# Weights and inputs laid out by partition in DRAM, and twenty matmuls of a zero tile at the start of TensorE's program

## The chip, the cores and the metric

The program runs on all eight cores of one Trainium2 chip. Every core does the same work on its own four sequences of the batch, with its own copy of all weights in DRAM, and no core waits for another. The metric is the device time of the slowest core in microseconds (us). In this text PE is TensorE, DVE is VectorE, ACT is ScalarE, POOL is GpSimd, and SP is the engine whose queue issues nearly all DMA transfers.

## The reference

Two layers, each an attention block and a feed-forward block, on x of 32 sequences of 64 tokens with 256 features:

```python
x = x + L0_xattn(layernorm(x), ctx, wq, wk, wv, wo, wk_ctx, wv_ctx, ...)  # 16 query heads, 4 key heads, rms norm, rope
x = x + L0_ffn(layernorm(x), factors, bias)                              # x @ sum of 8 factors / sqrt(8) + bias
x = x + L1_xattn(layernorm(x), ctx, itok, W_kvc, W_dq, W_uq, ...)        # attention on compressed keys and queries
x = x + L1_ffn(layernorm(x), ln1_w, ..., W_in_base, W_up_base, W_down)   # 16 small heads modulate a gated MLP
```

In the first attention block, `q = x @ wq` (256 by 2048), `k = x @ wk` and `v = x @ wv` (256 by 512 each), and the same for the context with `wk_ctx` and `wv_ctx`; q and k are normalized by head and rotated, a softmax over 64 context keys and 64 causal own keys follows, and `out @ wo` (2048 by 256) closes it. This is the part that runs while the first transfers land.

## The kernel before, in words

Each core has 256 tokens, in two tiles of 128. The five engines run programs written out by hand; each engine works strictly in the order of its own program, and semaphores say when an instruction may go. So the order of everything around the change is the order of the calls at the end of each engine's block.

SP issues the loads in one fixed order: x, the context (`cT`), `wk_ctx` (`wkc`), `wk` (`wks_raw`), a table (`first`), the first quarter of `wq`, `wv_ctx` (`wvc`), `wv` (`wvs_raw`), three more quarters of `wq`, four quarters of `wo`, then small tables (`key_w`, `wkvc`, `late`, `wqr`, bias, segment numbers). After them it waits until the seventh projected chunk is done (`chunk_ready` at `KEYS_END`) and only then issues the large weights of the second layer, `mla_q` and `mla_v`, which go into the place of the first layer's key weights. The eight factors, `mod_w`, the gate and up weights (`wg_raw`), `wb` and `wd_raw` follow under waits of their own.

The weights stand in DRAM as the reference has them, row by row. A tile of 256 by 512 is read into 128 partitions with two rows for each partition, so each partition takes two separate runs of 512 numbers (`weights`, L271 to L272); a quarter of `wq` takes two runs of 512 numbers out of rows of 2048 (L281), a quarter of `wo` four runs of 256 (L290), x and the context two runs of 256.

TensorE begins with the transposition of normalized x, two tiles (`transpose_x`, L1344). Then come the projections: `project(j)` for twelve chunks in the order of `CHUNKS`, where a chunk is one tile of 128 tokens times 512 columns of a weight. Chunk 0 is the context's keys in plain fp32 (L1289), chunk 1 the own keys and chunks 2 to 4 the first queries, each as three matmuls of a high and a low part (`matmul3`, L111 to L113). `values(0)` and `values(1)` (L1309) multiply the context with `wvc`.

Weights that go through `matmul3` are split on their arrival: ACT writes the high part (`key_high`, `query_high`, `value_high`, L517), DVE the low one (`key_low`, `query_low`, `value_low`, L938). ACT's order is: x's two tiles, `key_high`, `query_high(0)`, the squares of chunks 0 and 1, `value_high`, `query_high(1)`. DVE splits the third and fourth quarter of `wq` whole (`query_high` on DVE, L955). From the squares follow a mean (DVE, L945), a power (POOL, L351), the norm (DVE, L968) and the rotation (DVE, then POOL, L359) of each chunk.

`modT` is a tile of 128 by 256 that DVE clears at its start (L901), signalled by `halves_done`; it is first used for its own purpose in the last block. `s_ps` is the PSUM bank of the scores and is first written by `values(0)`.

Of the kernel before, what the change touches and what calls it, by code (L numbers as in the profile page):

```python
# [28 lines left out]
TOK = SPC * SEQ  # L29
# [86 lines left out]
def program(nc, dram):  # L116
    with ExitStack() as ctx:  # L117
# [3 lines left out]
        s = {n: ctx.enter_context(nc.semaphore(n)) for n in SEMAPHORES}  # L121
# [35 lines left out]
        fac = sb("fac", [P, 2, CK, D])  # L157
# [110 lines left out]

        @block.sync
        def _(sp):  # L270
            def weights(dst, src, sem):  # L271
                sp.dma_start(dst, dram[src].rearrange("(c p) n -> p c n", p=P)).then_inc(sem, 16)  # L272

            sp.dma_start(xres[:], dram["x"].rearrange("(t p) d -> p t d", p=P)).then_inc(s["x_in"], 16)
            weights(cT[:], "ctxT", s["ctx_in"])
            weights(wkc[:], "wk_ctx", s["ctx_in"])
            weights(wks_raw[:], "wk", s["ks_in"])
            sp.dma_start(first[:], dram["first"]).then_inc(s["tables_in"], 16)

            def query_weights(g):  # L280
                sp.dma_start(wq_raw[:, g], dram["wq"][:, g * QW:(g + 1) * QW].rearrange("(c p) n -> p c n", p=P)  # L281
                             ).then_inc(s[f"wq_in{g}"], 16)

            query_weights(0)
            weights(wvc[:], "wv_ctx", s["vc_in"])
            weights(wvs_raw[:], "wv", s["vs_in"])
            for g in range(1, G):
                query_weights(g)
            for g in range(G):
                sp.dma_start(wo[:, g * HPG:(g + 1) * HPG],  # L290
                             dram["wo"][g * QW:(g + 1) * QW, :].rearrange("(h p) n -> p h n", p=P)).then_inc(s[f"wo_in{g}"], 16)
            sp.dma_start(key_w[:], dram["key_w"]).then_inc(s["late_in"], 16)
            weights(wkv[:, :, 0:KC], "wkvc", s["late_in"])
            sp.dma_start(late[:], dram["late"]).then_inc(s["late_in"], 16)
            sp.dma_start(wqr_raw[:], dram["wqr"].rearrange("k (h r) -> k h r", h=H)).then_inc(s["wqr_in"], 16)
            sp.dma_start(bias[:], dram["ffn_bias"].partition_broadcast(P)).then_inc(s["seg_in"], 16)
            sp.dma_start(seg_i[:], dram["seg"]).then_inc(s["seg_in"], 16)

            sp.wait_ge(s["chunk_ready"], KEYS_END)
            sp.wait_ge(s["v_ready"], 4)  # L300
            sp.dma_start(mla_q[:], dram["mla_q"]).then_inc(s["mla_q_in"], 16)
            sp.dma_start(mla_v[:], dram["mla_v"]).then_inc(s["mla_v_in"], 16)
            for r in range(RANK):
                if r >= 2:

                    sp.wait_ge(s["fadd_done"], max(1, r - 2))
                dst = fsum[:] if r == 0 else fac[:, r % 2]
                sp.dma_start(dst, dram["factors"][r].rearrange("(c p) n -> p c n", p=P)).then_inc(s[f"fac_in{r % 2}"], 16)
# [11 lines left out]
            sp.dma_start(wd_raw[:], dram["w_downT"].rearrange("(f p) n -> p f n", p=P)).then_inc(s["wd_in"], 16)  # L320
# [956 lines left out]

        @block.tensor
        def _(pe):
            def project(j):  # L1280

                kind, t, g = CHUNKS[j]
# [378 lines left out]
            def down(m):  # L1661
# [203 lines left out]
def layout(inputs):  # L1865

    a = {}
    for n in ("wq", "wk", "wv", "wo", "wk_ctx", "wv_ctx"):
        a[n] = inputs["L0_xattn_" + n]
    a["factors"], a["ffn_bias"] = inputs["L0_ffn_factors"], inputs["L0_ffn_bias"]  # L1870
    w = {n: np.asarray(inputs["L1_xattn_W_" + n]) for n in ("kvc", "dq", "uq", "qr", "uk", "kr", "uv", "o")}
# [10 lines left out]
    a.update(ident=c["ident"],  # L1882
             first=np.concatenate([c["masks"], c["cos_t"], c["sin_t"]] + [np.tile(w, (P, 1)) for w in nw] + [nw[1][:, None]], 1),
             late=np.concatenate([late[n] for n in LATE], 1),
             key_w=np.concatenate([w["kvc"].T, w["kr"]], 1), wkvc=w["kvc"], wqr=w["qr"],
             mla_q=np.concatenate([by_partition(w["uq"].T), by_partition(w["uk"].T)], 1),
             mla_v=np.concatenate([by_partition(w["uv"].T), by_partition(w["o"])], 1),
             mod_w=np.concatenate([by_partition(x) for x in (f["Wq"].T, f["Wk"].T, f["Wo"], f["Wv"])], 1),
             wb=f["B"], w_inT=f["W_in_base"].T, w_upT=f["W_up_base"].T, w_downT=f["W_down"].T)
# [16 lines left out]
```

## Time and profile before

| what | us |
|---|---|
| median of 3 runs (178.2 to 179.89) | 178.21 |
| the profiled execution's own time | 178.04 |
| its span, first to last instruction of its slowest core | 176.2 |
| spans of the eight cores | 172.6 to 176.2 |
| PE busy | 151.2 (86%) |
| DVE, ACT, POOL busy | 104.3, 98.8, 90.1 |

The page is that of core 6, the slowest. What lies around its span is 178.04 - 176.2 = 1.84 us. Times within a core count from that core's own first instruction, and a row of the trace's timeline says when a group of instructions began, how long it took, and in brackets how long its engine was idle before it and what ended the idle time. A row of a table by stage gives, for each engine, busy us and the count of instructions, then the clock that was granted to TensorE (1.00 is 2.4 GHz), the mean busy share of the 16 DMA engines and the GB/s that they moved.

### The profile page before, as it was taken

What the parts mean: (1) busy time and instruction counts of PE and PEld (TensorE: products, weight loads), DVE (VectorE), ACT (ScalarE), POOL (GpSimd) and SP (SyncE); (2) the same over time, 40 slices, a digit from 0 to 9 for tenths busy, and PEclk for the clock granted to TensorE, in tenths of its full rate; (3) what the DMA queues carried; (4) which work ended last, traced back from release to release, by engine and by line L of the source; (5) the groups of instructions that cost most, each with busy time, mean ns of one, the idle gap of its engine ahead of it and who ended that gap; (6) DMA issues with size and microseconds to landing.
All of it is one profiled execution on the core that took longest, in us unless ns stands there. A gap on an engine that the chain in (4) does not pass through costs nothing. (4 is left out here: it accounts for less than half of the span.)

```text
span 176.2 us, 3262 instructions; the slowest of 8 cores (172.6 to 176.2 us)
## 1 busy us (share of the span) xinstructions
PE 151.2 (86%) x1090; PEld 116.4 (66%) x1090; DVE 104.3 (59%) x230; ACT 98.8 (56%) x309; POOL 90.1 (51%) x96
## 2 busy tenths in 40 slices
PE   0376977797998999999989986998999989978993
PEld 0123554484986976999868754776877767766892
DVE  1634679899679654525415479149656532869760
ACT  2126593799597588566426673444772467336320
POOL 1243346765798939777406997549443560052000
PEclk9999999999999999999999999999999999999999
DMA  5799999319982111249854000000000000000010
GB/s 153 207 241 265 326 304 254 100 33 372 279 331 87 55 45 59 60 138 306 334 118 165 4 2 0 4 2 0 4 0 0 4 0 0 4 0 0 0 33 32
DMA packets 10608, 19.03 MB, mean 108 GB/s; under 512 B 1040, under 2 KB 7376, under 8 KB 10208
## 3 DMA queue, kind: packets, MB, share of 16 engines
q1 hardware_dynamic: 10448, 18.76, 34.5%
q8 instruction: 9, 0.15, 0.3%
q10 hardware_dynamic: 144, 0.07, 0.1%
q14 instruction: 7, 0.06, 0.1%
HBM read 18.56 MB, written 0.26 MB: 107 GB/s over the span
## 5 line engine op out<-in xcount | busy, mean ns | idle before, releaser
L372 POOL TENSOR_TENSOR prob<-prob,s_inv 128x512 f32<-128x512 f32 x16 | 17.1, 1066 | 22.2 <-DVE s_inv L1012 19.6
L351 POOL TENSOR_TENSOR rs<-ms,minus_half 128x4 f32<-128x4 f32 x12 | 14.1, 1178 | 10.5 <-DVE ms L945 10.0
L359 POOL TENSOR_TENSOR qr<-qc,qs 128x512 f32<-128x512 f32 x10 | 12.7, 1269 | 6.9 <-DVE qs L979 6.9
L615 ACT ACTIVATE probT<-t_ps 128x512 f32<-128x512 f32 x16 | 9.5, 596 | 11.0 <-PE t_ps L1371 10.9
L1397 PE MATMUL out_ps<-wo,att 128*128 128x256 f32 x64 | 15.2, 381 | 0.0
L566 ACT ACTIVATE sq<-q_ps 128x128 f32<-128x128 f32 x48 | 12.6, 283 | 3.9 <-PE q_ps L113 3.5
L1397 PEld LDWEIGHTS out_ps<-wo,att 128*128 128x128 f32 x64 | 11.5, 190 | 1.6 <-issue 0.4
L602 ACT ACTIVATE prob<-s_ps,s_bias 128x128 f32<-128x128 f32 x32 | 11.3, 376 | 1.2 <-DVE s_bias L987 1.1
L396 POOL TENSOR_TENSOR qf<-qc,qs 128x256 f32<-128x256 f32 x8 | 6.0, 752 | 10.8 <-DVE qs L1070 10.8
L1371 PE MATMUL t_ps<-ident,prob 128*128 128x128 f32 x64 | 9.9, 277 | 1.9 <-POOL prob L372 1.9
L566 ACT ACTIVATION_READ_ACCUMULATOR sq<-q_ps 128x1 f32 x48 | 10.3, 215 | 0.0
L415 POOL TENSOR_TENSOR wg_lo<-wg_raw,wg_hi 128x512 fp32r<-128x512 f32 x8 | 10.2, 1271 | 0.0
L977 DVE TENSOR_TENSOR qc<-qn,cos_w 128x512 f32<-128x512 f32 x10 | 9.3, 932 | 0.9 <-POOL qr L359 0.9
L379 POOL TENSOR_TENSOR fsum<-fsum,fac 128x512 f32<-128x512 f32 x7 | 9.0, 1285 | 1.7 <-DMA fac<-in_factors 1.7
L1371 PEld LDWEIGHTS t_ps<-ident,prob 128*128 128x128 f32 x64 | 7.4, 140 | 3.6 <-POOL prob L372 2.3
L968 DVE TENSOR_TENSOR qn<-q_ps,rs 128x512 f32<-128x512 f32 x12 | 8.2, 685 | 2.5 <-POOL rs L351 1.5
L111 PE MATMUL q_ps<-wq_hi,xT_lo 128*128 128x512 f32 x16 | 7.4, 462 | 2.5 <-DVE wq_lo L938 1.4
L609 ACT ACTIVATE prob<-sq 128x512 f32<-128x512 f32 x8 | 5.0, 631 | 7.0 <-DVE sq L1004 6.9
L1358 PE MATMUL s_ps<-keysT,qT 128*128 128x128 f32 x64 | 8.5, 276 | 0.2 <-ACT prob L602 0.2
L1358 PEld LDWEIGHTS s_ps<-keysT,qT 128*128 128x128 f32 x64 | 8.1, 191 | 0.7 <-issue 0.4
L1010 DVE TENSOR_REDUCE s_sum<-prob 128x8 f32<-128x512 f32 x8 | 5.5, 685 | 5.0 <-ACT prob L609 5.0
L1383 PE MATMUL o_ps<-probT,vals 128*128 128x256 f32 x32 | 8.4, 385 | 0.0
(244 smaller groups left out, 427.8 us busy)
## 6 DMA issues: line engine op xcount, KB each, us to landing
mla_v<-in_mla_v SPq DMA_DIRECT2D x1, 2560.0 KB, 15.0
wq_raw<-in_wq SPq DMA_DIRECT2D x4, 512.0 KB, 15.0
wo<-in_wo SPq DMA_DIRECT2D x4, 512.0 KB, 16.3
fac<-in_factors SPq DMA_DIRECT2D x7, 256.0 KB, 2.7
mla_q<-in_mla_q SPq DMA_DIRECT2D x1, 1280.0 KB, 7.1
mod_w<-in_mod_w SPq DMA_DIRECT2D x1, 1024.0 KB, 8.3
wg_raw<-in_w_upT SPq DMA_DIRECT2D x1, 1024.0 KB, 10.3
wg_raw<-in_w_inT SPq DMA_DIRECT2D x1, 1024.0 KB, 12.4
```

The lines of the kernel that those rows point to most:

```text
L351: pool.tensor_tensor(rs[:, j % 2], ms[:, j % 2], minus_half[:, 0:G], ALU.pow).then_inc(s["rs_done"], 1)
L359: pool.tensor_tensor(qr[:, n % 2], qc[:], qs[:], ALU.add).then_inc(s["radd_done"], 1)
L372: pool.tensor_tensor(p, p, along(s_inv[:, v % 2, 0:blocks], 2, 512 // blocks), ALU.mult).then_inc(s["pn_done"], 1)
L379: pool.tensor_tensor(fsum[:], fsum[:], fac[:, r % 2], ALU.add).then_inc(s["fadd_done"], 1)
L415: pool.tensor_tensor(wg_lo[:, row, cols], wg_raw[:, row, cols], wg_hi[:, row, cols].bitcast(F32), ALU.subtract).then_inc(s["wglo_done"], 1)
L566: last = act.activation(sq[:, g], q_ps[j % 2][:, g * HD:(g + 1) * HD], ACT.Square, accum_out=ss[:, j % 2, g:g + 1])
L602: last = act.activation(prob[:, b, k * P:(k + 1) * P], s_ps[:, k * P:(k + 1) * P], ACT.Exp, bias=s_bias[:, b, k:k + 1], accum_out=s_sum[:, ...
L615: act.activation(probT[:, v % 2], t_ps[:], ACT.Copy).then_inc(s["pt_done"], 1)
L977: dve.tensor_tensor(qc[:], qn[:, j % 2], along(cos_w[:, k], 1, G), ALU.mult)
L1358: pe.matmul(s_ps[:, k * P:(k + 1) * P], qT[:, b, q, 2 * h:2 * h + 2].rearrange("p h t -> p (h t)"), keysT[:, SPT * t + q, g], start=k == 0 ...
L1371: last = pe.transpose(t_ps[:, k * P:(k + 1) * P], prob[:, v % 2, k * P:(k + 1) * P], ident[:])
L1397: last = pe.matmul(out_ps[:, t * D:(t + 1) * D], att0[:, u % 2, h], wo[:, g * HPG + h], start=g == 0 and h == 0, stop=g == G - 1 and h == ...
```

## The change

Three things. First, every array that was read with several runs per partition is laid out on the host so that a partition's data is one run: `by_partition` is applied to x, the context, `wk`, `wv`, `wk_ctx`, `wv_ctx`, the four quarters of `wq` and of `wo`, the eight factors, `wkvc`, `w_in`, `w_up` and `w_down`. Second, SP's loads of them read [128, n] arrays as they stand (`rows`). Third, TensorE gets `fill`: 16 matmuls of the zero tile `modT` with itself into `s_ps` ahead of x's transposition, after a wait for `halves_done`, and 4 behind it. Order, semaphores and sizes of all transfers stay.

```diff
+            def rows(dst, src, sem):
+                sp.dma_start(dst.rearrange("p c n -> p (c n)"), src).then_inc(sem, 16)
             def weights(dst, src, sem):
-                sp.dma_start(dst, dram[src].rearrange("(c p) n -> p c n", p=P)).then_inc(sem, 16)
-            sp.dma_start(xres[:], dram["x"].rearrange("(t p) d -> p t d", p=P)).then_inc(s["x_in"], 16)
+                rows(dst, dram[src], sem)
+            weights(xres[:], "x", s["x_in"])
...
             def query_weights(g):
-                sp.dma_start(wq_raw[:, g], dram["wq"][:, g * QW:(g + 1) * QW].rearrange("(c p) n -> p c n", p=P)
-                             ).then_inc(s[f"wq_in{g}"], 16)
+                rows(wq_raw[:, g], dram["wq"][g], s[f"wq_in{g}"])
...
-                             dram["wo"][g * QW:(g + 1) * QW, :].rearrange("(h p) n -> p h n", p=P)).then_inc(s[f"wo_in{g}"], 16)
+                rows(wo[:, g * HPG:(g + 1) * HPG], dram["wo"][g], s[f"wo_in{g}"])
...
+            def fill(n):
+                for _ in range(n):
+                    pe.matmul(s_ps[:, 0:TOK], modT[:, 0:P], modT[:], start=True, stop=True, skip_group_check=True)
...
+            pe.wait_ge(s["halves_done"], 1)
+            fill(16)
             transpose_x(0, 0)
             transpose_x(0, 1)
+            fill(4)
             project(0)
...
+        a[n] = by_partition(x0[n])
+    a["wq"] = np.stack([by_partition(x0["wq"][:, g * QW:(g + 1) * QW]) for g in range(G)])
+    a["wo"] = np.stack([by_partition(x0["wo"][g * QW:(g + 1) * QW]) for g in range(G)])
...
+    return [dict(shared, in_x=np.ascontiguousarray(by_partition(x[k])), in_ctxT=np.ascontiguousarray(by_partition(ctx[k].T)),
```

The head of TensorE's program, as one piece of the difference between the two kernels (a row is a line, an operation, what it writes and reads, and its shape):

```order
-L1344 MATMUL n_ps<-ident,xn 128x128 x2
-L1344 MATMUL out_ps<-ident,xn 128x128 x2
-L1289 MATMUL q_ps<-wkc,cT 128x512 x2
+L1279 UNCONDITIONAL_BRANCH
+L1284 MATMUL s_ps<-modT 128x256 x16
+L1350 MATMUL n_ps<-ident,xn 128x128 x2
+L1350 MATMUL out_ps<-ident,xn 128x128 x2
+L1284 MATMUL s_ps<-modT 128x256 x4
+L1295 MATMUL q_ps<-wkc,cT 128x512 x2
```

The sixteen and the four multiplications stand around the transposition of x; nothing else of TensorE's program moved.

The head of SP's queue before; a shape of 128x2x512 is two runs of 512 numbers for each of 128 partitions:

```order
L274 DMA xres<-in_x 128x2x256
L272 DMA cT<-in_ctxT 128x2x256
L272 DMA wkc<-in_wk_ctx 128x2x512
L272 DMA wks_raw<-in_wk 128x2x512
L278 DMA first<-in_first 128x705
L281 DMA wq_raw<-in_wq 128x2x512
L272 DMA wvc<-in_wv_ctx 128x2x512
L272 DMA wvs_raw<-in_wv 128x2x512
L281 DMA wq_raw<-in_wq 128x2x512 x3
L290 DMA wo<-in_wo 128x4x256 x4
```

The same place of SP's queue in the changed kernel:

```order
L273 DMA xres<-in_x 128x512
L273 DMA cT<-in_ctxT 128x512
L273 DMA wkc<-in_wk_ctx 128x1024
L273 DMA wks_raw<-in_wk 128x1024
L282 DMA first<-in_first 128x705
L273 DMA wq_raw<-in_wq 128x1024
L273 DMA wvc<-in_wv_ctx 128x1024
L273 DMA wvs_raw<-in_wv 128x1024
L273 DMA wq_raw<-in_wq 128x1024 x3
L273 DMA wo<-in_wo 128x1024 x4
```

The transfers stand in the same order with the same bytes; each partition's part is now one run in place of two or four.

## Rows read from the trace of the kernel before

**Rows 1.** All cores: span and mean granted TensorE clock of each.

```profile
core 0: 172.6 us, clock 1.000
...
core 3: 173.1 us, clock 1.000
...
core 6: 176.2 us, clock 0.998
core 7: 174.1 us, clock 0.990
```

**Rows 2.** Chain that ended last, core 6, its first piece: start, length, what.

```profile
121.41 0.32 DVE xn L922
```

**Rows 3.** Timeline of SP's queue, core 6: start, length, instruction.

```profile
36.67 0.33 SPq L301 DMA_DIRECT2D mla_q<-in_mla_q  x1
```

**Rows 4.** Timeline of SP's queue, core 0.

```profile
32.99 0.33 SPq L301 DMA_DIRECT2D mla_q<-in_mla_q  x1
```

**Rows 5.** Timeline, core 6: the first weights and who waits for them.

```profile
4.02 0.43 DVE L916 BATCH_NORM_STATS2 bst<-xres 128x6 f32<-128x256 f32 x1 [2.85 <-DMA xres<-in_x]
...
8.75 3.43 PE L1289 MATMUL q_ps<-wkc,cT 128*128 128x512 f32 x4 [1.08 <-DMA wkc<-in_wk_ctx]
...
13.14 0.47 PE L111 MATMUL q_ps<-wks_hi,xT_lo 128*128 128x512 f32 x1 [0.96 <-DVE wks_lo L938]
...
20.82 1.06 ACT L517 ACTIVATE wq_hi<-wq_raw 128x1024 fp32r<-128x1024 f32 x1 [1.50 <-DMA wq_raw<-in_wq]
...
25.72 1.28 DVE L955 CAST wq_hi<-wq_raw 128x1024 fp32r<-128x1024 f32 x2
```

**Rows 6.** Timeline, core 0: the same splits of wq.

```profile
12.05 1.06 ACT L517 ACTIVATE wq_hi<-wq_raw 128x1024 fp32r<-128x1024 f32 x1 [1.06 <-DMA wq_raw<-in_wq]
...
16.48 1.06 ACT L517 ACTIVATE wq_hi<-wq_raw 128x1024 fp32r<-128x1024 f32 x1
...
22.03 1.28 DVE L955 CAST wq_hi<-wq_raw 128x1024 fp32r<-128x1024 f32 x2
```

**Rows 7.** By stage, core 6: engines, then granted clock, DMA share, GB/s.

```profile
8.00:12.00 4.00, 3.25 (x4) 1.18 (x4) 0.89 (x2) 1.15 (x2) 0.55 (x2) 1.00 0.96 247
12.00:16.00 4.00, 1.80 (x7) 1.05 (x6) 2.22 (x5) 1.38 (x5) 2.44 (x5) 1.00 0.95 253
16.00:20.00 4.00, 3.66 (x9) 1.78 (x10) 2.51 (x5) 2.90 (x15) 2.03 (x2) 1.00 0.98 317
...
40.00:44.00 4.00, 3.12 (x14) 1.80 (x12) 3.81 (x11) 3.88 (x20) 2.23 (x2) 1.00 1.08 376
```

**Rows 8.** By stage, core 7.

```profile
8.00:12.00 4.00, 3.21 (x6) 1.09 (x4) 1.27 (x3) 1.44 (x2) 0.93 (x2) 1.00 1.03 373
...
36.00:40.00 4.00, 3.31 (x15) 2.27 (x15) 4.00 (x10) 3.91 (x19) 2.12 (x3) 1.00 1.05 420
40.00:44.00 4.00, 3.99 (x36) 3.42 (x35) 2.96 (x6) 3.08 (x18) 3.86 (x4) 1.00 0.98 369
```

**Rows 9.** Timeline, core 6: the tile of zeros, x's transposition, a later fp32 projection.

```profile
0.90 0.27 DVE L901 MEMSET modT<- 128x256 f32 x1
...
6.16 0.66 PE L1344 MATMUL n_ps<-ident,xn 128*128 128x128 f32 x2 [6.16 <-DVE xn L922]
...
31.11 1.98 PE L1289 MATMUL q_ps<-wkc,cT 128*128 128x512 f32 x4 [0.65 <-DVE qn L968]
```

**Rows 10.** Chain of core 6, last block: one fp32r matmul of 256 columns.

```profile
166.34 0.12 PE out_ps L111
```

**Rows 11.** Timeline, core 6: the table late, and the norm that runs beside it.

```profile
33.85 0.66 PE L1406 MATMUL n_ps<-key_w 64*128 64x64 f32 x4 [0.76 <-DMA late<-in_late]
...
34.23 0.69 DVE L968 TENSOR_TENSOR qn<-q_ps,rs 128x512 f32<-128x512 f32 x1 [0.24 <-POOL rs L351]
```

**Rows 12.** By stage, core 7, in the last block.

```profile
153.00:156.00 3.00, 2.62 (x9) 2.24 (x10) 2.05 (x5) 2.01 (x4) 1.93 (x3) 0.60 0.00 0
```

**Rows 13.** The page's part on the span in slices: DMA packets of core 6.

```profile
DMA packets 10608, 19.03 MB, mean 108 GB/s; under 512 B 1040, under 2 KB 7376, under 8 KB 10208
```

More of the change, by code:

```diff
@@ L289, in _ @@
             for g in range(G):
-                sp.dma_start(wo[:, g * HPG:(g + 1) * HPG],
-                             dram["wo"][g * QW:(g + 1) * QW, :].rearrange("(h p) n -> p h n", p=P)).then_inc(s[f"wo_in{g}"], 16)
+                rows(wo[:, g * HPG:(g + 1) * HPG], dram["wo"][g], s[f"wo_in{g}"])
             sp.dma_start(key_w[:], dram["key_w"]).then_inc(s["late_in"], 16)
-            weights(wkv[:, :, 0:KC], "wkvc", s["late_in"])
+            sp.dma_start(wkv[:, :, 0:KC], dram["wkvc"].rearrange("p (c n) -> p c n", c=CK)).then_inc(s["late_in"], 16)
             sp.dma_start(late[:], dram["late"]).then_inc(s["late_in"], 16)
@@ L306, in _ @@
                     sp.wait_ge(s["fadd_done"], max(1, r - 2))
-                dst = fsum[:] if r == 0 else fac[:, r % 2]
-                sp.dma_start(dst, dram["factors"][r].rearrange("(c p) n -> p c n", p=P)).then_inc(s[f"fac_in{r % 2}"], 16)
+                rows(fsum[:] if r == 0 else fac[:, r % 2], dram["factors"][r], s[f"fac_in{r % 2}"])
             sp.wait_ge(s["job_ready"], 9)
@@ L318, in _ @@
                 sp.dma_start(wb[32 * k:32 * k + RA, :], dram["wb"]).then_inc(s["wb_in"], 16)
-            sp.dma_start(wd_raw[:], dram["w_downT"].rearrange("(f p) n -> p f n", p=P)).then_inc(s["wd_in"], 16)
+            weights(wd_raw[:], "w_downT", s["wd_in"])
             for t in range(TT):
@@ L1867, in layout @@
     a = {}
[L1868 to L1871, printed above, removed]
     def by_partition(x):
         return x.reshape(-1, P, x.shape[1]).transpose(1, 0, 2).reshape(P, -1)
+    x0 = {n: np.asarray(inputs["L0_xattn_" + n]) for n in ("wq", "wk", "wv", "wo", "wk_ctx", "wv_ctx")}
+    for n in ("wk", "wv", "wk_ctx", "wv_ctx"):
+        a[n] = by_partition(x0[n])
+    a["wq"] = np.stack([by_partition(x0["wq"][:, g * QW:(g + 1) * QW]) for g in range(G)])
+    a["wo"] = np.stack([by_partition(x0["wo"][g * QW:(g + 1) * QW]) for g in range(G)])
+    a["factors"], a["ffn_bias"] = np.stack([by_partition(x) for x in np.asarray(inputs["L0_ffn_factors"])]), inputs["L0_ffn_bias"]
+    w = {n: np.asarray(inputs["L1_xattn_W_" + n]) for n in ("kvc", "dq", "uq", "qr", "uk", "kr", "uv", "o")}
     f = {n: np.asarray(inputs["L1_ffn_" + n]) for n in ("ln1_w", "ln2_w", "Wq", "Wk", "Wv", "Wo", "A", "B", "W_in_base", "W_up_base", "W_down")}
@@ L1884, in layout @@
              late=np.concatenate([late[n] for n in LATE], 1),
-             key_w=np.concatenate([w["kvc"].T, w["kr"]], 1), wkvc=w["kvc"], wqr=w["qr"],
+             key_w=np.concatenate([w["kvc"].T, w["kr"]], 1), wkvc=by_partition(w["kvc"]), wqr=w["qr"],
              mla_q=np.concatenate([by_partition(w["uq"].T), by_partition(w["uk"].T)], 1),
@@ L1888, in layout @@
              mod_w=np.concatenate([by_partition(x) for x in (f["Wq"].T, f["Wk"].T, f["Wo"], f["Wv"])], 1),
-             wb=f["B"], w_inT=f["W_in_base"].T, w_upT=f["W_up_base"].T, w_downT=f["W_down"].T)
+             wb=f["B"], w_inT=by_partition(f["W_in_base"].T), w_upT=by_partition(f["W_up_base"].T),
+             w_downT=by_partition(f["W_down"].T))
     shared = {"in_" + k: np.ascontiguousarray(v) for k, v in a.items()}
```

1 line of the change is left out of this document (removed).

## The prediction

> **What bounds the kernel now.** I read the cores first. Core 6 sets the time with 176.2 us, and cores 1, 2 and 4 read like it, while cores 0 and 3 need 172.6 and 173.1 and core 7, with core 5 like it, needs 174.1 [rows 1]. Eight cores with the same program fall into two groups, so the first question is where the late group loses its 3.6 us.
>
> The chain that ended last does not say: its first piece stands at 121.41 us [rows 2], long after the loads. So I compared one fixed event on a late and an early core. SP issues `mla_q` when the seventh chunk is projected: at 36.67 us on core 6 [rows 3] and at 32.99 on core 0 [rows 4]. The difference is 3.68 us, and the spans differ by 176.2 - 172.6 = 3.6. All of the loss is there by 37 us, and from there the two cores run in step. **What the first 37 us gain or lose reaches the end almost in full**, which makes this stage the one to price.
>
> Inside it the late core waits for transfers. On core 6 x has landed at 4.02 us, PE waits 1.08 us for `wkc` until 8.75, 0.96 for the split `wk` until 13.14, and ACT waits 1.50 us for the second quarter of `wq` until 20.82 [rows 5]. Core 0 begins that same split at 16.48 without having waited for the transfer; its last wait for `wq` was 1.06 us, ended at 12.05 [rows 6]. The next big piece, DVE's split of the third and fourth quarters, begins at 25.72 on core 6 and at 22.03 on core 0 [rows 5, 6]: 3.69 us apart, the final difference already. So the landing of the second `wq` quarter on the late cores is the event that carries the time: 4.34 us later than on core 0, of which 3.69 remain after the order of ACT and DVE has taken its part.
>
> The tables by stage show why. From 8 to 20 us the DMA engines of core 6 are busy for 0.95 to 0.98 of the time but move only 247, 253 and 317 GB/s, 272 in the mean [rows 7]. Core 7, with the same transfers, moves 373 from 8 to 12 us [rows 8]. Of each two neighbours, 0 and 1, 2 and 3, 4 and 5, 6 and 7, one is early and one late, which looks as if the two drew on one supply: together 247 + 373 = 620 GB/s. Later, with the long runs of `mla_q` and `mla_v` (10 and 20 KB per partition by their sizes), the same two cores move 376 and 369 in their stretches of 40 to 44 us [rows 7, 8]: equal shares, and 745 together. The two cores' clocks start apart by an unknown bit, so the sums are rough.
>
> **The change part by part, layout.** Bytes and order stay. `wk`, `wv`, their context twins and the quarters of `wq` go from two runs of 2 KB per partition to one of 4 KB, x and the context from 1 KB to 2 KB, `wo` from four runs of 1 KB to one of 4 KB. No row has a 4 KB run under this contention, so the price is bounded. Below: no gain, 272 GB/s stays. Above: half of 745, so 372 GB/s. I take half of the present sum, 620 / 2 = 310 GB/s, equal shares as the long runs have them but no larger sum: the new runs of 4 KB are nearer to the present 2 KB than to 10 and 20 KB. From x's landing at 4.02 to the second `wq` quarter at 20.82 the late core needs 16.8 us [rows 5]; at 310 in place of 272 this shrinks by 16.8 x (1 - 272/310) = **2.1 us**. At 372 it would be 4.5, but the split of the last quarters can't begin earlier than the compute allows, which core 0 shows at 22.03: the gain is cut at 3.69.
>
> The Trainium skill says on the page "HBM Reference" (Specifications) that the two cores of a domain share some 716 GB/s and get about 358 each when both stream. The sum of 745 in the long runs agrees within the roughness of the two clocks, and the 620 lies below it; at 358, as an estimate, the term would be 16.8 x (1 - 272/358) = 4.0 us, cut at 3.69 as above.
>
> After that landing the path is compute, with one more transfer beside it: the table `late`, for which PE waits 0.76 us until 33.85 on core 6, while the norm that the seventh chunk needs runs from 34.23 for 0.69 us [rows 11]. PE's work behind `late` and that norm end together, so `late` must come earlier by the same 2.1 us. It lies behind `wo`, whose runs grow fourfold, so I cost it at nothing. If it didn't move, up to 2.1 us of the gain would end in this wait.
>
> The factors, gate, up and down weights load later with the same rule. Cores 0 and 6 run in step from 37 us on though their transfers meet different traffic, so I cost these at nothing; the equal ends are the cover.
>
> **The change, the zero matmuls.** An fp32 projection of a chunk takes 3.43 us at 8.75 but 1.98 at 31.11 on the same line [rows 5, 9]: the first runs at half speed, 1.2 against 2.4 GHz, though the granted clock reads 1.00 there [rows 7]. The Trainium skill, page "TensorE: Matmul & The Clock Gate" (Part 1), holds that the halved clock is the default and that activity lifts it; the two durations agree.
>
> One fp32r matmul of 256 columns takes 0.12 us at full speed [rows 10], so 0.24 at half. Sixteen cost 1.9 to 3.8 us from the end of the clearing at 0.90 + 0.27 = 1.17 [rows 9], and are over by 5.0 at the latest. Their cover is PE's wait for x until 6.16; with it gone they would hold x back by their whole length. The four behind the transposition cost 0.5 to 1.0 us, and PE is idle for 1.08 us before 8.75 [rows 5]. Even if `wkc` came earlier and they lay bare, chunk 0 ends at 8.75 + 3.43 = 12.18, and chunk 1 waits for `wk` until 13.14 [rows 5]: 0.96 us of slack. What they can give is 3.43 - 1.98 = 1.45 us for chunk 0, before a wait that ends later. While `wk`'s landing bounds chunk 1 this is worth **nothing**; it would be spent only if `wk` came over 0.96 us earlier.
>
> **Sum.** 178.04 for the profiled execution, minus 2.1, plus nothing: **175.9 us**. That execution lies 0.17 us below the median, 178.21.
>
> **The rivals.**
> *The late cores catch up in full.* The supply grows with the runs, both cores near 372. Speaking for it: 745 in the long runs. Against: 4 KB is not 10. 178.04 - 3.6 = 174.4; if the early cores' own wait for `wq`, 1.06 us [rows 6], goes too and the clock no longer holds chunk 0, 173.4.
> *The layout does not matter.* What limits the late core is the supply shared with its neighbour and not the runs: DMA engines are busy at 0.95 with only 247 GB/s, so transfers take long for another reason than their count. Then 178.0.
> *The neighbour takes the gain*, the case on the other side. Core 7 moves 420 GB/s with long runs [rows 8]. If 4 KB runs let it go at 420 while the sum stays 620, core 6 keeps 200; from 8 to 16 us it moved 2.0 MB at 250, for which it would need 10 us, 2 us more: 180.0. It decides at a sum of 420 + 250 = 670: above it the late core gains anyway. Against it: the equal 376 and 369.
> *The clock falls on the slowest core.* On core 7 the granted clock is 0.60 from 153 to 156 us [rows 12], and cores 7 and 5, clock 0.990, end 1.0 to 1.5 us behind cores 0 and 3 [rows 1]. Today these are early cores, so it costs nothing. With all cores near 174.1 such a fall adds up to 1.2 us to the forecast: 177.1. The fills leave that place as it is.
>
> **How the numbers follow.** My forecast, equal shares and 175.9, has 0.42; the clock's fall on top of it 0.12; the full catching up 0.13; no effect 0.21; the neighbour's gain 0.12. A measurement of this kernel tells about 1%, 1.8 us, from no change. Faster by more (below 176.4) are the first and third case, 0.55; within it the second and fourth, 0.33; slower the last, 0.12. The range reaches from 173.4, the end of the full catching up, to 178.8, past no effect; it leaves out the last case and a little more. For the forecast's own case it is 174.9 to 176.4.
>
> **What would show it.** Right: SP issues `mla_q` on the slowest core near 34.6 us in place of 36.67; the second `wq` quarter lands near 18.7 on the late cores; their rates from 8 to 20 us are near 310 GB/s and the two groups of cores draw together; the packets fall from 10608 [rows 13] by some 5,000 (`wo` alone loses 3 x 128 in each of 4 transfers, the factors 128 in each of 8, `w_down` 7 x 128). The fills end before x is there, chunk 0 takes less than 3.43 us, and the wait of chunk 1 for `wk` stays. Wrong: late cores still near 250 GB/s with half the packets (layout does not matter), one core near 400 and its neighbour near 200 (neighbour), a longer wait for `late`, or a second stretch at half clock before 20 us.

## The result, and the profile after

| what | before | after |
|---|---|---|
| median, six executions of each on one chip (us) | 178.92 (178.20 to 179.89) | 176.86 (175.97 to 177.24) |
| the profiled execution | 178.04 | 177.04 |
| its span | 176.2, core 6 | 175.2, core 5 |
| spans of the eight cores | 172.6 to 176.2 | 173.0 to 175.2 |
| DMA packets | 10608 | 5616 |

The ratio is 0.9881 with a 95% interval of 0.9842 to 0.9920: 1.2% faster, 2.06 us between the medians. The forecast was 175.9 us, and 176.86 is 0.96 above it. Ratios leave out the few executions in which one die or both ran some per cent longer at a lower clock; medians count them.

All cores of the changed kernel, with the span and the mean granted TensorE clock:

```profile
core 0: 173.4 us, clock 1.000
core 1: 173.5 us, clock 0.990
core 2: 173.8 us, clock 1.000
core 3: 173.7 us, clock 1.000
core 4: 174.8 us, clock 0.980
core 5: 175.2 us, clock 0.980
core 6: 174.6 us, clock 0.990
core 7: 173.0 us, clock 0.988
```

The early and the late group of [rows 1] are gone. Cores 1, 2, 4 and 6 no longer stand together; the slowest are now 4, 5 and 6, and each of them has a clock below 1. The event that carried the difference before, SP's issue of `mla_q`, has drawn together. Timeline of SP's queue, core 0, then core 3 (the latest of the eight), then core 6 with the small table `key_w` ahead of it:

```profile
34.30 0.33 SPq L303 DMA_DIRECT2D mla_q<-in_mla_q  x1
```

```profile
34.58 0.33 SPq L303 DMA_DIRECT2D mla_q<-in_mla_q  x1
```

```profile
10.18 0.76 SPq L294 DMA_DIRECT2D key_w<-in_key_w  x1
...
34.46 0.33 SPq L303 DMA_DIRECT2D mla_q<-in_mla_q  x1
```

Core 6 issues it 36.67 - 34.46 = 2.21 us earlier than in [rows 3], core 0 34.30 - 32.99 = 1.31 us later than in [rows 4]. The latest of all eight moves from 36.72 (core 2) to 34.58. Timeline of core 6, the rows that answer to [rows 5] and [rows 9]:

```profile
1.22 3.78 PE L1284 MATMUL s_ps<-modT 128*128 128x256 f32 x16 [1.22 <-DVE modT L902]
...
3.76 0.43 DVE L917 BATCH_NORM_STATS2 bst<-xres 128x6 f32<-128x256 f32 x1 [2.59 <-DMA xres<-in_x]
...
7.07 1.20 PE L1284 MATMUL s_ps<-modT 128*128 128x256 f32 x4
9.04 3.78 PE L1295 MATMUL q_ps<-wkc,cT 128*128 128x512 f32 x4 [0.77 <-DMA wkc<-in_wk_ctx]
12.61 0.76 PE L111 MATMUL q_ps<-wks_hi,xT_lo 128*128 128x512 f32 x1
...
18.09 1.06 ACT L518 ACTIVATE wq_hi<-wq_raw 128x1024 fp32r<-128x1024 f32 x1 [0.15 <-DMA wq_raw<-in_wq]
...
23.51 1.28 DVE L956 CAST wq_hi<-wq_raw 128x1024 fp32r<-128x1024 f32 x2
...
30.82 0.66 PE L1412 MATMUL n_ps<-key_w 64*128 64x64 f32 x4
```

The second quarter of `wq` is split at 18.09 in place of 20.82, the third and fourth at 23.51 in place of 25.72. PE no longer waits for `late`. The sixteen zero matmuls take 3.78 us, 0.236 each, and end at 5.00; chunk 0 still takes 3.78.

By stage, core 6 and core 7 (the last three columns are granted clock, DMA share, GB/s):

```profile
8.00:12.00 4.00, 3.23 (x6) 1.17 (x4) 1.06 (x2) 1.06 (x1) 0.38 (x1) 1.00 0.95 307
12.00:16.00 4.00, 3.49 (x9) 1.93 (x9) 2.69 (x6) 2.52 (x13) 2.47 (x7) 1.00 0.98 324
16.00:20.00 4.00, 4.00 (x13) 2.16 (x12) 2.88 (x5) 3.66 (x10) 1.89 (x2) 1.00 1.02 342
```

```profile
8.00:12.00 4.00, 3.30 (x4) 1.17 (x4) 1.08 (x2) 1.06 (x1) 0.60 (x1) 0.57 0.97 313
12.00:16.00 4.00, 2.90 (x10) 1.72 (x10) 2.74 (x6) 2.69 (x14) 2.68 (x7) 1.00 0.98 317
```

From 8 to 12 us the pair moves 307 + 313 = 620 GB/s, where it was 247 + 373 = 620 in [rows 7, 8]: the same sum, in halves. The other pairs read likewise (303 to 319 GB/s on every core).

From 16 to 20 us the sum is not the same. Here core 6 before has 317 GB/s [rows 7]. Core 7 in that stage, before and then after:

```profile
16.00:20.00 4.00, 3.75 (x16) 2.27 (x14) 3.76 (x5) 3.79 (x6) 1.18 (x2) 1.00 0.91 236
```

```profile
16.00:20.00 4.00, 4.00 (x14) 2.25 (x14) 3.27 (x5) 3.77 (x10) 1.72 (x2) 1.00 0.99 337
```

The pair moves 317 + 236 = 553 GB/s before and 342 + 337 = 679 after; over the four pairs it is 456 to 553 against 679 to 700. So the change divides the rate evenly, and in this last stage it also raises it.

The new slowest cores lose their time late. By stage, core 5, in the last block, and its timeline there:

```profile
152.00:154.00 2.00, 1.27 (x32) 0.99 (x32) 1.50 (x3) 0.12 (x1) 0.85 (x1) 1.00 0.00 0
154.00:156.00 2.00, 1.75 (x7) 1.56 (x8) 1.27 (x3) 1.14 (x3) 1.43 (x2) 0.64 0.00 0
156.00:158.00 2.00, 2.00 (x6) 1.40 (x5) 1.75 (x4) 1.07 (x3) 1.04 (x1) 0.50 0.00 0
```

```profile
154.25 0.85 PE L1377 MATMUL t_ps<-ident,prob 128*128 128x128 f32 x4 [0.91 <-POOL prob L373]
154.75 1.20 PE L1654 MATMUL q_ps<-wb,modT 128*128 128x512 f32 x2
155.75 0.63 PE L111 MATMUL n_ps<-wg_hi,xT_lo 128*128 128x512 f32 x1
```

Timeline of core 1, same work, without the fall:

```profile
154.11 0.66 PE L1377 MATMUL t_ps<-ident,prob 128*128 128x128 f32 x4 [0.91 <-POOL prob L373]
154.52 0.71 PE L1654 MATMUL q_ps<-wb,modT 128*128 128x512 f32 x2
155.07 0.40 PE L111 MATMUL n_ps<-wg_hi,xT_lo 128*128 128x512 f32 x1
```

Cores 4, 5 and 6 fall to half clock there, the other five don't; cores 1 and 7 owe their 0.990 and 0.988 to the start, where both read 0.57 from 8 to 12 us. Core 5 issues `mla_q` at 34.12 and core 2 at 33.95, 0.17 apart; they end 1.4 us apart. The difference, 1.2 us, is the fall.

### The profile page after: what moved, and what is told of

It reads as the page before. It is cut to its first block and busy times, and to the rows that moved or that the text cites. A ratio compares the mean times of both kernels' runs of the same rounds, so it can differ in the third digit from the quotient of the medians.

```text
span 175.2 us, 3302 instructions; the slowest of 8 cores (173.0 to 175.2 us)
## 1 busy us (share of the span) xinstructions
PE 156.3 (89%) x1110; PEld 121.4 (69%) x1110; DVE 104.9 (60%) x230; ACT 99.2 (57%) x309; POOL 90.1 (51%) x96
## 2 busy tenths in 40 slices
DMA packets 5616, 19.03 MB, mean 109 GB/s; under 512 B 1040, under 2 KB 1744, under 8 KB 4832
## 5 line engine op out<-in xcount | busy, mean ns | idle before, releaser
L1069 DVE TENSOR_TENSOR qc<-q_ps,late 128x256 f32<-128x256 f32 x8 | 3.4, 421 | 8.5 <-ACT qf L679 8.5
```

## The experiments

The first question was which part of the change carries the gain, the second why the shares of two neighbours become equal, the third what sets the time now. "Neighbours" are the pairs 0 and 1, 2 and 3, 4 and 5, 6 and 7. The last three columns come from SP's row for `mla_q`, read on all eight cores of each profile: the mean, the latest, and the mean difference between the neighbours of a pair. A profile is one execution; the ratio compares executions on one chip and is the measure of the time. Differences of half a us and less in the mean of `mla_q` are not resolved: runs 1, 7 and 12 have the same program up to there and read 34.49, 34.54 and 35.02.

| kernel | median, us | ratio to before (95%) | mean | latest | apart |
|---|---|---|---|---|---|
| before | 178.92 | | 34.92 | 36.72 | 2.91 |
| changed | 176.86 | 0.9881 (0.9842 to 0.9920) | 34.24 | 34.58 | 0.42 |
| 1 layout, no fills | 177.03 | 0.9922 (0.9892 to 0.9952) | 34.49 | 34.69 | 0.12 |
| 2 fills alone | 179.12 | 1.0020 (0.9990 to 1.0051) | 35.73 | 38.69 | 2.64 |
| 3 first weights' layout | 176.90 | 0.9905 (0.9868 to 0.9943) | 34.49 | 35.36 | 0.53 |
| 4 later arrays' layout | 179.61 | 1.0023 (0.9979 to 1.0067) | 35.66 | 38.84 | 2.21 |
| 5 gaps, runs of 2 KB | 178.08 | 0.9962 (0.9931 to 0.9994) | 35.59 | 36.53 | 0.72 |
| 6 wq alone | 177.24 | 0.9936 (0.9897 to 0.9975) | 35.11 | 35.86 | 0.32 |
| 7 six matmuls near 153.5 us | 176.35 | 0.9878 (0.9824 to 0.9932) | 34.54 | 35.23 | 0.41 |
| 8 the same, `first` later | 176.70 | 0.9890 (0.9855 to 0.9925) | 34.99 | 35.83 | 0.80 |
| 9 wq in four arrays | 177.53 | 0.9899 (0.9849 to 0.9949) | 35.63 | 37.10 | 0.31 |
| 10 wq interleaved | 177.85 | 0.9922 (0.9886 to 0.9958) | 35.07 | 36.97 | 1.85 |
| 11 changed, again | 177.03 | 0.9859 (0.9815 to 0.9903) | 34.60 | 35.14 | 0.23 |
| 12 six matmuls, again | 176.53 | 0.9831 (0.9784 to 0.9878) | 35.02 | 35.59 | 0.37 |

Runs 1 to 4, 5 to 8 and 9 to 12 each had one chip; the kernel before had a median of 178.52, 179.02 and 179.24 there.

**1. Layout without the fills.**

```diff
-            pe.wait_ge(s["halves_done"], 1)
-            fill(16)
             transpose_x(0, 0)
             transpose_x(0, 1)
-            fill(4)
             project(0)
```

> The changed kernel without its twenty zero matmuls, all arrays by partition. Theory (the first weights' longer runs even out the shares of two neighbouring cores, and the fills are worth nothing): the same time as the changed kernel within 0.5 us, so a ratio to the kernel before near 0.988; mla_q issued between 33.9 and 34.7 us on all cores; 310 to 325 GB/s on both cores of a pair from 8 to 16 us. Rival, the fills carry part of the gain: 0.5 us or more slower than the changed kernel, and chunk 0 longer. Rival, the fills do harm (the clock rises for them, then falls back until 11 us): 0.3 to 0.5 us faster.

177.03 us, beside 176.86 and, in run 11, 177.03 with the fills. The latest `mla_q` is at 34.69. From 8 to 16 us the cores move 278 to 323 GB/s, lower at places than I expected, but two neighbours differ by 28 at most. The layout carries the gain.

**2. The fills without the layout**, the opposite edit on the kernel before.

> The kernel before with the twenty zero matmuls alone. Theory: no change, a ratio of 1.00 within 0.4%, with mla_q still issued near 33 us on one core of each pair and near 36.5 on the other; the fills end by 5.0 us before x is there. Rival, the fills carry part of the gain: up to 1.45 us, a ratio of 0.992.

The ratio is 1.002 and the interval holds 1: no change. The neighbours are apart as before, now with cores 0, 2, 5 and 7 late and not 1, 2, 4 and 6. So which one of a pair is late is no property of the core.

**3. By partition only what is loaded first.** Against the kernel of run 1:

```diff
-                rows(wo[:, g * HPG:(g + 1) * HPG], dram["wo"][g], s[f"wo_in{g}"])
+                sp.dma_start(wo[:, g * HPG:(g + 1) * HPG],
+                             dram["wo"][g * QW:(g + 1) * QW, :].rearrange("(h p) n -> p h n", p=P)).then_inc(s[f"wo_in{g}"], 16)
...
-                rows(fsum[:] if r == 0 else fac[:, r % 2], dram["factors"][r], s[f"fac_in{r % 2}"])
+                dst = fsum[:] if r == 0 else fac[:, r % 2]
+                sp.dma_start(dst, dram["factors"][r].rearrange("(c p) n -> p c n", p=P)).then_inc(s[f"fac_in{r % 2}"], 16)
```

> By partition are only x, the context, wk_ctx, wk, wq, wv_ctx and wv; wo, wkvc, the factors, gate, up and down weights are read as before; no fills. Theory: the whole gain, a ratio near 0.988, mla_q at 33.9 to 34.7 us on all cores; the wait of PE for the table late may stay, since wo still has runs of 1 KB ahead of it, and would give back at most 0.8 us. Rival, the later arrays carry the gain (wo's 512 short runs for each SP issue hold the queue): a ratio near 1.00.

The whole gain is there. The wait for `late` is back on five of the eight cores; timeline of core 3, which has the longest:

```profile
31.56 0.66 PE L1417 MATMUL n_ps<-key_w 64*128 64x64 f32 x4 [1.21 <-DMA late<-in_late]
```

That core issues `mla_q` at 34.23, no later than the others, so even 1.21 us of this wait lay beside other work.

**4. By partition only what is loaded later.**

```diff
-            weights(xres[:], "x", s["x_in"])
-            weights(cT[:], "ctxT", s["ctx_in"])
+            sp.dma_start(xres[:], dram["x"].rearrange("(t p) d -> p t d", p=P)).then_inc(s["x_in"], 16)
+            weights_rows(cT[:], "ctxT", s["ctx_in"])
...
-                rows(wq_raw[:, g], dram["wq"][g], s[f"wq_in{g}"])
+                sp.dma_start(wq_raw[:, g], dram["wq"][:, g * QW:(g + 1) * QW].rearrange("(c p) n -> p c n", p=P)
+                             ).then_inc(s[f"wq_in{g}"], 16)
```

> The complement: by partition are only wo, wkvc, the factors, gate, up and down weights; x and the first weights are read as before; no fills. Theory: no change, a ratio of 1.00 within 0.4%, late cores at 247 to 253 GB/s from 8 to 16 us, mla_q near 36.5 us there. Rival: a ratio near 0.988.

No change, and unequal shares: 252 against 342 GB/s on cores 0 and 1 from 8 to 12 us. In this execution both cores of the pair 4 and 5 were late, 228 and 248, with `mla_q` at 38.84 and 37.82. This run and run 3 settle that the first weights carry the gain and the later arrays nothing measurable.

**5. Runs of 2 KB that lie together.** The first weights keep the new layout, but with 64 unused numbers between the two halves of each partition, so that a partition is read in two runs again:

```diff
+            def pieces(dst, src, sem):
+                sp.dma_start(dst, src.rearrange("p (c n) -> p c n", c=CK)[:, :, 0:QW]).then_inc(sem, 16)
...
-                rows(wq_raw[:, g], dram["wq"][g], s[f"wq_in{g}"])
+                pieces(wq_raw[:, g], dram["wq"][g], s[f"wq_in{g}"])
...
+    def gapped(x):
+        return np.pad(x.reshape(-1, P, x.shape[1]).transpose(1, 0, 2), ((0, 0), (0, 0), (0, 64))).reshape(P, -1)
```

> As the changed kernel without fills, but wk_ctx, wk, the quarters of wq, wv_ctx and wv have a gap of 256 bytes in DRAM between the two halves of each partition, so that each partition is read in two runs of 2 KB again, which now lie next to each other in DRAM. Theory (the length of a run, a packet, sets how two neighbours share): unequal shares come back, near 250 and 370 GB/s from 8 to 16 us, mla_q near 36.5 us on the late cores, a ratio of 1.00. Rival (the places in DRAM matter: the two runs of a partition stood 256 KB or more apart, with steps of 2 or 8 KB between partitions): equal shares stay, a ratio near 0.99, mla_q near 34.4 us everywhere.

My theory fell in part here. The shares are equal with runs of 2 KB. By stage, core 6, and below it core 7:

```profile
8.00:12.00 4.00, 3.03 (x4) 1.18 (x4) 0.20 (x1) 0.78 (x1) 0.00 (x0) 1.00 0.99 280
```

```profile
8.00:12.00 4.00, 3.12 (x5) 1.18 (x4) 0.55 (x3) 1.44 (x2) 0.00 (x0) 1.00 1.00 292
```

But the rival's ratio didn't come either. `mla_q` is 1.10 us later in the mean than in run 1 (35.59 against 34.49; run 7, on the same chip as this run, has 34.54), and the ratio, 0.9962, gives back half of run 1's gain. In the mean over the cores the rates are 288, 305 and 327 GB/s from 8, 12 and 16 us, where run 1 has 300, 310 and 344. What is missing up to 18.2 us is some 4 x 12 + 4 x 5 + 2.2 x 17 = 105 KB, 0.35 us at 300 GB/s. So the lower rate explains a third of the 1.10 us; the rest stays open. A run's length thus seems to count for the landing; it does not decide how neighbours share.

**6. wq alone by partition**, all else as before.

```diff
-                sp.dma_start(wq_raw[:, g], dram["wq"][:, g * QW:(g + 1) * QW].rearrange("(c p) n -> p c n", p=P)
-                             ).then_inc(s[f"wq_in{g}"], 16)
+                sp.dma_start(wq_raw[:, g].rearrange("p c n -> p (c n)"), dram["wq"][g]).then_inc(s[f"wq_in{g}"], 16)
```

> The kernel before with the four quarters of wq alone laid out by partition. Theory (all first weights with 2 KB runs hold their core back): part of the gain; wq is half of the first weights' bytes up to the second quarter, but stands behind them, so mla_q lies between 34.4 and 36.5 us on the late cores and the ratio between 0.990 and 1.00. Rival (wq's step of 8 KB between rows is the cause): the whole gain, a ratio near 0.99 and mla_q near 34.4 us on all cores. Rival (the shares are settled by the loads ahead of wq): no gain, 1.00.

Neighbours are 0.32 us apart in the mean: equal shares from this one array. The mean, 35.11, lies 0.6 above that of run 1, where the others have long runs as well, but only 0.1 above that of run 12, which loads the same way as run 1. The ratio is 0.9936, inside the theory's range; the equal shares are what the rival with the 8 KB step had forecast.

**9. wq in four arrays, row by row.** From runs 5 and 6 I took a new theory: in the kernel before, neighbouring partitions read `wq` with a step of 8 KB, of which 2 KB are wanted, and this step is what lets one neighbour get ahead. Against the kernel before:

```diff
-                sp.dma_start(wq_raw[:, g], dram["wq"][:, g * QW:(g + 1) * QW].rearrange("(c p) n -> p c n", p=P)
+                sp.dma_start(wq_raw[:, g], dram["wq"][g].rearrange("(c p) n -> p c n", p=P)
...
+    a["wq"] = np.stack([np.asarray(a["wq"])[:, g * QW:(g + 1) * QW] for g in range(G)])
```

> The kernel before, but the four quarters of wq lie in DRAM as four arrays of 256 by 512 each, row by row like wk. Each partition is still read in two runs of 2 KB, 256 KB apart; only the step from a partition's run to its neighbour's falls from 8 to 2 KB. Theory (after the runs with wq alone and with gaps: the 8 KB step is what lets one neighbour get ahead, not the length of a run): equal shares near 300 GB/s from 8 to 16 us on both cores of a pair, mla_q within 1 us on all cores, near 35 us, a ratio near 0.995. Rival (the two runs of a partition must lie together): unequal shares as before, 250 and 370 GB/s, mla_q 2.5 us apart, a ratio of 1.00.

The instructions and the 10608 packets are those of the kernel before. The step changed, and with it the distance between the two runs of one partition, which the expectation overlooks: 256 KB here, 1 MB before. By stage, core 0, then core 1:

```profile
8.00:12.00 4.00, 3.62 (x6) 1.42 (x6) 0.85 (x2) 1.42 (x3) 0.00 (x0) 1.00 0.97 291
12.00:16.00 4.00, 2.32 (x8) 1.34 (x8) 2.87 (x5) 2.04 (x9) 3.03 (x6) 1.00 0.96 331
```

```profile
8.00:12.00 4.00, 3.99 (x6) 1.38 (x6) 1.67 (x3) 1.57 (x3) 0.54 (x1) 1.00 1.00 289
12.00:16.00 4.00, 1.99 (x7) 1.34 (x8) 2.00 (x5) 1.75 (x8) 2.27 (x6) 1.00 0.99 328
```

The shares are equal in every pair, the neighbours 0.31 us apart in the mean, and the ratio is 0.9899. One part of the expectation missed: `mla_q` was not within 1 us on all cores but from 34.71 to 37.10, since cores 2 and 3 both came late. Pairs differ from each other; the two of a pair hardly do.

**10. Runs of 4 KB with a step of 16 KB.** The counterpart: the kernel of run 1, with the quarters of `wq` interleaved.

```diff
-                rows(wq_raw[:, g], dram["wq"][g], s[f"wq_in{g}"])
+                rows(wq_raw[:, g], dram["wq"][:, g * CK * QW:(g + 1) * CK * QW], s[f"wq_in{g}"])
...
-    a["wq"] = np.stack([by_partition(x0["wq"][:, g * QW:(g + 1) * QW]) for g in range(G)])
+    a["wq"] = np.concatenate([by_partition(x0["wq"][:, g * QW:(g + 1) * QW]) for g in range(G)], 1)
```

> The changed kernel without fills, but wq's four quarters interleaved in DRAM: each partition's quarter is one run of 4 KB, and the step from a partition to the next is 16 KB. Theory (the step): unequal shares come back although the runs are 4 KB and the packets as few as in the changed kernel; mla_q 2 us or more apart between neighbours, a ratio near 1.00. Rival (the length of a run is enough): equal shares, mla_q near 34.4 us on all, a ratio near 0.99.

By stage, core 6, then core 7:

```profile
8.00:12.00 4.00, 2.85 (x4) 0.98 (x4) 1.50 (x2) 1.29 (x2) 0.70 (x1) 1.00 0.98 368
12.00:16.00 4.00, 3.69 (x11) 2.11 (x12) 2.60 (x7) 3.35 (x18) 3.89 (x7) 1.00 1.04 289
```

```profile
8.00:12.00 4.00, 2.98 (x5) 0.79 (x5) 1.88 (x3) 1.06 (x1) 0.63 (x1) 1.00 0.95 217
12.00:16.00 4.00, 1.59 (x7) 1.01 (x7) 1.09 (x4) 1.48 (x6) 1.63 (x6) 1.00 0.97 270
```

Unequal shares are back in all four pairs from 8 to 12 us (237 and 342, 241 and 364, 359 and 247, 368 and 217), with run 1's instructions and its few packets. They last shorter than before, where core 6 still had 253 against 372 from 12 to 16 us. The price is smaller too: 177.85 us beside 177.03 of the changed kernel on this chip, not the 179.24 of before. The theory's "ratio near 1.00" missed. Each partition has only one run here, so the distance between two runs of a partition is not needed for unequal shares. Runs 9 and 10 show that the places of `wq`'s pieces in DRAM make the shares unequal; whether it is the step itself or the 2 MB over which a quarter is then spread, in place of 512 KB, they don't tell apart. That the longer runs let the late core recover is argued, not shown. In time the two runs can't be told apart (0.9899 and 0.9922, with overlapping intervals), so how the 2 us divide between equal shares and longer runs stays open. The latest `mla_q`, 36.97 on core 0, may not be all due to the transfers: the granted clock there is 0.50 from 16 to 20 us.

The trace of the kernel before shows the same cause from another side: the shares part where `wq` begins. Core 6, then core 7, in single microseconds:

```profile
8.00:9.00 1.00, 0.25 (x1) 0.25 (x2) 0.42 (x1) 0.09 (x1) 0.00 (x0) 1.00 0.88 315
11.00:12.00 1.00, 1.00 (x2) 0.00 (x0) 0.47 (x1) 0.50 (x1) 0.55 (x2) 1.00 0.97 166
```

```profile
8.00:9.00 1.00, 0.99 (x3) 0.50 (x2) 0.57 (x2) 0.39 (x1) 0.00 (x0) 1.00 1.05 293
11.00:12.00 1.00, 0.22 (x1) 0.00 (x0) 0.57 (x1) 0.39 (x1) 0.93 (x2) 1.00 1.04 404
```

Up to 10 us both have moved nearly the same, 1.95 and 1.98 MB, and what is issued ahead of `wq`'s first quarter (the first five loads and `ident`) comes to 2.0 MB.

The Trainium skill, page "DMA: Bandwidth & Descriptors" (Latency and other measured facts), reports that copies slow down where the step between the rows of neighbouring partitions in DRAM is a large power of two, measured from 512 KiB to 8 MiB, and advises to lay tiles out contiguously. The direction agrees with runs 9 and 10. At 8 and 16 KB the trace shows two things: from 8 to 12 us the sum of cores 6 and 7 hardly moves (620 GB/s before and after, 585 in run 10) and its division does; and while the quarters of `wq` are read later, the sum falls too. From 16 to 20 us that pair moves 553 GB/s before and 669 in run 9, where only `wq` lies otherwise; from 12 to 16 us it moves 559 in run 10 and 639 in run 1.

**7 and 12. Six multiplications in a wait of the last block.** The kernel of run 1, with PE's wait of 0.9 us for the probabilities filled:

```diff
+            def hold(n):
+                for t in range(TT):
+                    pe.wait_ge(of("ha_done", t), 1)
+                    pe.wait_ge(of("xlo_done", t), 2)
+                for _ in range(n):
+                    pe.matmul(n_ps[:, 0:TOK], xT_hi[:, 0, 0], wg_hi[:, 0, 0:TOK], start=True, stop=True, skip_group_check=True)
...
             scores3(3)
+            hold(6)
             transpose_probs(14)
```

> The changed kernel without fills, and with six multiplications of 256 columns on TensorE in its wait of 0.9 us for the probabilities in the last block, near 153.5 us; their result isn't used. Theory (that wait lets the granted clock fall on some cores, which then set the time): no granted clock under 0.95 from 154 to 158 us on any core, spans of 173.0 to 174.0, some 0.5 to 1.2 us faster than without. Rival (the fall has another cause, for example the load of the whole chip): some cores still show 0.5 to 0.7 there and the time stays near 176.9 us.

> The changed kernel without fills and with the six multiplications in the wait near 153.5 us, once more. Theory (they keep the granted clock up there): no core below 0.95 from 152 to 160 us, and a time 0.3 to 0.8 us below that of the changed kernel beside it. Rival (the earlier profiles showed no fall by luck): falls on one to three cores, the same time.

Timeline of core 5 in run 12; what follows the six begins without a wait:

```profile
152.18 1.43 PE L1601 MATMUL s_ps<-kd,qm 64*64 64x64 f32 x32
153.54 0.98 PE L1287 MATMUL n_ps<-wg_hi,xT_hi 128*128 128x256 f32 x6
154.53 0.66 PE L1380 MATMUL t_ps<-ident,prob 128*128 128x128 f32 x4
```

From the scores' start to the transposition it takes 2.35 us, as in core 5 of the changed kernel (151.91 to 154.25): they delay nothing. In the three profiles with the six (runs 7, 8 and 12) no core of 24 falls below 0.95 from 152 to 160 us. In the eleven other profiles, the changed kernel's and that of before among them, 15 of 88 do. Without the six and without fills, in the fourteen executions compared in runs 1 and 3, the slowest core has a mean clock of 0.989 or 0.990; in eight of the nine compared in runs 7 and 12 it has 0.999 or 1.000. (The changed kernel's own 0.971 to 0.990 on the slowest core is no fair measure, since its fills go with a low clock at the start.) So the fall goes with this wait, though five of eight cores of the changed kernel have the same 0.91 us of waiting and no fall. The spans miss the 173.0 to 174.0 expected: 173.2 to 174.5 in run 7. The times are 0.51 below the changed kernel's first median, 176.86, on another chip, and 0.50 below its second, 177.03 (runs 12 and 11, one chip), but the intervals of the ratios overlap: this version is at least as fast, and half a microsecond was seen twice without being resolved.

**8. The table `first` behind the first quarter of wq**, on the kernel of run 7; its readers move back with it.

```diff
-            sp.dma_start(first[:], dram["first"]).then_inc(s["tables_in"], 16)
...
             query_weights(0)
+            sp.dma_start(first[:], dram["first"]).then_inc(s["tables_in"], 16)
...
-            masks()
             query_low(0)
             mean_squares(0)
+            masks()
             mean_squares(1)
```

> The kernel with the six multiplications, and the table first (352.5 KB) issued behind the first quarter of wq; DVE's masks and GpSimd's rope tables, which read it, come after the mean squares of chunk 0 and the powers of chunk 1. The first quarter's split would begin 1.1 us earlier (352.5 KB at some 310 GB/s), near 12.6 us. Theory (from 8 to 16 us the landings carry the time): mla_q 0.4 to 1.0 us earlier, near 33.6 us, the whole as much faster. Rival (from 15 us on TensorE's own work carries it, wv_ctx lands as before): no change.

Timeline of ACT, core 2:

```profile
10.78 1.06 ACT L518 ACTIVATE wq_hi<-wq_raw 128x1024 fp32r<-128x1024 f32 x1 [0.23 <-DMA wq_raw<-in_wq]
18.30 1.06 ACT L518 ACTIVATE wq_hi<-wq_raw 128x1024 fp32r<-128x1024 f32 x1 [0.35 <-DMA wq_raw<-in_wq]
```

The first quarter came 1.3 to 2.2 us earlier than in run 1, at 10.78 to 12.34, more than I expected, and `mla_q` no earlier. The rival's forecast holds. That the second quarter and the work behind it carry the time fits, since as many bytes lie ahead of that quarter as before, but it isn't separated from the clock: on cores 0, 1 and 3 the granted clock was 0.68 to 0.75 from 12 to 16 us, and two of these are the latest.

**11. The changed kernel again**, no edit, as the measure on the chip of run 12.

> The changed kernel once more, on the chip of the run beside it, as the measure for it: 0.985 to 0.992 of the kernel before; on some cores the granted clock falls below 0.7 near 155 us.

The ratio is 0.9859 and core 3 falls to 0.50 from 156 to 158 us. Its core 6 also bears on what the fills can give. Timeline of PE, and one stage of the same core:

```profile
7.63 1.88 PE L1295 MATMUL q_ps<-wkc,cT 128*128 128x512 f32 x4
12.78 0.77 PE L111 MATMUL q_ps<-wks_hi,xT_lo 128*128 128x512 f32 x1 [3.27 <-DVE wks_lo L939]
```

```profile
12.00:16.00 4.00, 3.22 (x7) 2.32 (x8) 3.07 (x6) 2.37 (x12) 3.89 (x7) 0.50 1.02 308
```

Chunk 0 ran at full speed, 1.88 us, and PE then waited 3.27 us for `wks_lo` and did the next chunks at half clock. The core issues `mla_q` at 34.46 in both profiles of this kernel, with 3.78 and with 1.88 for chunk 0.

## Why the prediction was right, and where it was wrong

**What the first 37 us gain reaches the end: held.** Core 3 needs 173.7 - 34.58 = 139.1 us from `mla_q` to its end, core 6 before 176.2 - 36.67 = 139.5. The five cores without a late fall need 138.9 to 139.9 us, the three with one 140.1 to 141.1.

**Equal shares of an unchanged sum, 2.1 us: the size held, the reason did not.** I put 310 GB/s for both of a pair; they move 307 and 313 from 8 to 12 us. The sum was not unchanged throughout: with 307, 324 and 342 core 6 has 324 in the mean from 8 to 20 us, and from 16 to 20 us the pair's sum rises from 553 to 679. The latest `mla_q` is 34.58 (forecast 34.6), the second quarter is split at 18.34 on the latest core (forecast near 18.7). But the step that led there, "the new runs of 4 KB are nearer to the present 2 KB than to 10 and 20 KB", took the length of a run for the cause of equal shares. Runs 9 and 10 tell the two apart: 2 KB runs without the step share equally, 4 KB runs with it don't. The equal shares of `mla_q` and `mla_v`, from which I argued, fit this too, as both arrays were stored partition by partition already. The length seems to have an effect of its own that I hadn't separated, an earlier landing for all (35.59 to 34.49 in the mean, run 5 against run 1).

**Later loads at nothing, `late` at nothing: held.** Run 4 shows no gain from them (1.0023). `late` came early enough: SP issued `key_w` at 10.18 where it was 21.43 on core 6, and PE's wait is gone.

**The fills: worth nothing, as forecast; two details missed.** Alone they give nothing (run 2, 1.0020), and without them the median is the same (run 1, 177.03, and run 11, 177.03). They were costed at 3.8 us at half speed, and took 3.78, before x; the four took 1.20 us where 0.5 to 1.0 was forecast, and 0.77 of PE's wait behind them stayed. "Chunk 0 takes less than 3.43 us" failed on four cores (0, 1, 6 and 7, 3.45 to 3.78); over the cores it was 2.38 to 3.78, 3.28 in the mean, where it was 3.51 before. And the wait of chunk 1 for `wk` stayed on six cores but not on cores 0 and 6, where chunk 0 ran longest into it.

**The rivals.** The neighbour did not take the gain, and no full catching up came: the early cores lost 1.3 us on core 0 while the late ones won 2.2 on core 6. *The clock falls on the slowest core* is what the profile shows, on top of the forecast's own case: 1.2 us on core 5, where I had 1.2, and 177.04 us where I had 177.1. Without the falls the slowest core would still be core 5, with 175.2 - 1.2 = 174.0, and 174.0 + 1.84 = 175.8 the time, 0.1 from the 175.9. What failed is the weight: I gave the fall 0.12 and the forecast without it 0.42. Two of eight cores had it before, and once all cores end together any one that falls is the slowest; the medians, 176.86 and 177.03, lie at this rival's time.

**"Today these are early cores, so it costs nothing": true of the profiled execution alone.** There the slowest core has a clock of 0.998. Of the 58 executions of the kernel before that the experiments' ratios use, the slowest core has 0.971 to 0.990 in 41; a mean over a whole core doesn't say where its clock fell, but an execution whose slowest core keeps 0.997 or more, as the profiled one did, is the rarer kind, 17 of 58. The profile I forecast from, 178.04, lies 0.88 below the median of the comparison, 178.92. So the agreement of the measured 2.06 us with my 2.1 is in part luck: my base was too low and the fall after the change was left out, and the two errors nearly cancel in the difference.

## What to carry to other kernels

Where two neighbouring cores with the same transfers move unequal GB/s at an unchanged sum, look first at how far apart in DRAM the pieces of neighbouring partitions lie, and store each transfer's piece of a matrix as an array of its own. Longer runs gained as well (run 10, 0.9922), but the two gains were not told apart in size. Equalizing cores is by itself worth at most the distance of the slowest one to their mean (here 36.72 against 34.92 for `mla_q`); then the next spread, here the granted clock in the last block, sets the time. Read that spread from many executions: one profile can be of the rarer kind. Multiplications that fill a start-up wait brought nothing here, as the next wait ended later, whereas the same filling of a short wait deep in a dense stretch kept the clock up.

## What the runs showed of the hardware that was not expected

- A step of 8 KB (runs of 2 KB) or 16 KB (runs of 4 KB) between the pieces of neighbouring partitions made one core of a pair move 217 to 261 GB/s and the other 341 to 376 from 8 to 12 us, in 15 of 16 pairs (before and runs 2, 4 and 10); with steps of 2, 4 and 4.5 KB all cores moved 269 to 322. Which of the two is ahead differs from profile to profile. From 16 to 20 us the step of 8 KB also lowered the sum of a pair, 456 to 553 GB/s before against 665 to 748 in run 9. Why the shares part was not found out, nor whether the power of two matters, the 6 and 12 KB that a transfer passes over between its pieces, or the 2 MB over which it is spread; the 256 bytes of run 5 did the shares no harm, and nothing in between was tried.
- The granted clock reads 1.00 on core 6 from 8 to 12 us while an fp32 chunk takes 3.78 us, twice its 1.98 later. In the first microseconds the duration of a matmul tells the speed, and that column doesn't.
- Early full speed can be followed by half speed: core 6 of run 11 had chunk 0 in 1.88 us and 0.50 from 12 to 16 us after a wait of 3.27 us.
